# Weight pieces split in halves at fixed places of a step, and the first scores ahead of the first values

**Trace summary.** One profiled execution on the slowest core, in us unless ns is written; L12 is line 12 of the kernel. 1 busy time (PEld: TensorE's weight loads), 2 busy tenths in 40 slices (PEclk: granted clock), 3 DMA queues, 4 the chain that ended last, 5 costly groups with the idle time before them and its releaser, 6 DMA issues.

```text
span 550.8 us, 11985 instructions
## 1 busy us (share of the span) xinstructions
PE 503.6 (91%) x3223; PEld 419.3 (76%) x3224; DVE 296.1 (54%) x724; ACT 248.5 (45%) x660; POOL 177.6 (32%) x222
## 2 busy tenths in 40 slices
PE   4999999999419999999999999999999999999990
PEld 2888888887308787888888888887888888888870
DVE  2677888877617968743433333388533334333330
ACT  1567777767316848532323322277332323232320
POOL 6322565533640543512131312216221221213131
PEclk9999999999758999999999999999999999999996
DMA  7563222111248986512111121453212111211111
GB/s 261 189 222 115 96 80 69 60 50 63 85 117 310 334 257 217 158 29 29 28 23 25 29 29 29 129 176 97 29 29 30 29 29 29 29 28 24 25 19 19
DMA packets 27003, 49.86 MB, mean 91 GB/s; under 512 B 3296, under 2 KB 23904, under 8 KB 24928
## 3 DMA queue, kind: packets, MB, share of 16 engines
q1 hardware_dynamic: 17968, 32.18, 17.6%
q0 software_dynamic: 7296, 9.47, 10.4%
q10 hardware_dynamic: 1712, 7.88, 4.1%
HBM read 36.76 MB, written 12.75 MB: 90 GB/s over the span
## 4 chain that ended last, share of the span: by engine, by line
PE 84%; issue 5%; DMA 3%; POOL 2%; DVE 2%; ACT 0%; SPq 0%; DVEq 0%; POOLq 0%; ACTq 0%
PE ps_g L1110 20%; PE ps_u L1110 20%; PE ps_y L1126 13%; PE ps_t L1116 6%; PE ps_y L1125 5%; PE bank L574 3%; PE bank L583 3%; PE bank L606 2%; PE bank L634 2%; PE bank L565 2%; PE ps_s L599 2%; POOL expert_rows L408 2%; PE ps_x L1100 2%; DMA w_rest_s<-in_w_rest 1%; PE ps_s L591 1%
## 5 line engine op out<-in xcount | busy, mean ns | idle before, releaser
L1263 DVE TENSOR_TENSOR act_s<-silu,ps_u 128x512 f32<-128x512 f32 x76 | 52.1, 685 | 167.4 <-ACT silu L1187 167.4
L1187 ACT ACTIVATE silu<-ps_g 128x512 f32<-128x512 f32 x76 | 45.3, 596 | 186.5 <-PE ps_u L1110 186.5
L1126 PE MATMUL ps_y<-w_dn,a_hi 128*128 (+1 forms) x312 | 117.8, 406 | 1.0 <-DVE y_ring L1274 1.0
L1336 POOL CAST ids<-meta 128x1 int32 x39 | 17.7, 454 | 251.1 <-DVE y_ring L1274 225.6
L1320 POOL DMA_INDIRECT out<-y_out,ids x40 | 69.9, 1748 | 30.4 <-POOL y_out L1337 30.1
L1125 PE MATMUL ps_y<-w_dn,a_lo 128*128 (+1 forms) x273 | 79.6, 292 | 0.0
L1126 PEld LDWEIGHTS ps_y<-w_dn,a_hi 128*128 128x128 f32 x312 | 58.8, 188 | 11.4 <-issue 1.6
L1110 PE MATMUL ps_g<-w_hi,x_hi 128*128 128x512 f32 x152 | 62.4, 410 | 1.9 <-DVE x_lo L1258 1.8
L1110 PE MATMUL ps_u<-w_hi,x_hi 128*128 128x512 f32 x152 | 60.8, 400 | 0.0
L1110 PE MATMUL ps_u<-w_lo,x_hi 128*128 128x512 f32 x152 | 60.7, 399 | 0.0
L1110 PE MATMUL ps_g<-w_hi,x_lo 128*128 128x512 f32 x152 | 60.6, 399 | 0.0
(11 more groups left out here) (155 smaller groups left out, 891.3 us busy)
## 6 DMA issues: line engine op xcount, KB each, us to landing
raw<-in_w_experts SPq DMA_DIRECT2D x8, 2048.0 KB, 8.8
raw<-in_w_experts ACTq DMA_DIRECT2D x7, 1024.0 KB, 5.3
xb<-expert_rows SPq DMA_DIRECT2D x39, 129.0 KB
x_all<-in_x SPq DMA_DIRECT2D x16, 128.0 KB, 4.5
out<-x SPq DMA_DIRECT2D x16, 128.0 KB, 1.7
ctx_s<-in_ctx_t SPq DMA_DIRECT2D x15, 128.0 KB, 2.8
expert_rows<-pad_rows SPq DMA_DIRECT2D x8, 129.0 KB, 2.8
mask_s<-in_mask SPq DMA_DIRECT2D x8, 128.0 KB, 2.2
```

Of the source, the lines that this page charges most:

```text
L1126: ins = pe.matmul(ps_y2[:, :], a_hi[c][:, n, :], w, start=(k == 0), stop=(k == KI - 1))
L1187: act.activation(silu[c][:, :], ps_g[c][:, :], ACT.Silu).then_inc(silu_ok, 1)
L1263: dve.tensor_tensor(act_s[c][:, :], silu[c][:, :], ps_u[c][:, :], ALU.mult).then_inc(act_ok, 1)
```

**Old kernel.**

| what | before |
|---|---|
| time, median of three runs | 550.72 us (549.81 to 550.76) |
| the profiled execution's own time | 552.48 us |
| its span | 550.8 us |
| PE, DVE, ACT, POOL busy, share of the span | 91%, 54%, 45%, 32% |
| PE busy from 28 to 42 us, and from 70 to 84 us | 14.00 us, 13.33 us |
| first-stage normalisation on VectorE in step 6, without a piece | 0.40 us |

**Computes.**

```python
def block(x, ctx, mask):                       # x, ctx: 16 x 128 x 256
    q, k, v = norm(x) @ Wq + bq, ctx @ Wk + bk, ctx @ Wv + bv     # 8 heads of 32
    w = softmax(where(mask == 0, -1e10, q k^T / sqrt(32)))
    x = x + tanh(g_xattn) * ((w v) @ Wo + bo)
    h = norm(x)
    bids = sigmoid(h @ conf_w^T + conf_b) * wealth                 # 8 experts, 2 chosen
    y = sum over the two chosen experts of
        softmax(top bids) * ((silu(h @ gate^T) * (h @ up^T)) @ down^T)   # 256 -> 1024 -> 256
    return x + tanh(g_ffn) * y
```

**Modification.** Each piece of 128x1024 is rounded and split as two halves of 128x512. ScalarE rounds the first half ahead of `turned_1` and the second behind it. GpSimd splits the first half at the head of its step and the second when VectorE has finished `norm_2` of that step (`xn2_ok`). In the prologue the first batch's values move from ahead of the masks and queries to behind the first scores in step 0; the masks move behind the first queries; the queries' and keys' biases get a semaphore of their own; and the first `queries_keys` moves ahead of the statistics of batches 2 to 4. The first mask's load moves ahead of the value weights' load.

```diff
--- before.py
+++ after.py
@@ -258,7 +258,8 @@
      slot_ok, weigh, token_ok, pos_ok, counts_ps, dve_end) = (sem(n) for n in (
         "norm2", "var2", "pow2_ok", "xn2_ok", "x2t_ps", "x2t_ok", "z_ps", "ez_ok", "choice", "best_ok", "gap_ok",
         "oh_ok", "ratio_ok", "slot_ps", "slot_ok", "weigh", "token_ok", "pos_ok", "counts_ps", "dve_end"))
-    N_CONST = 3
+    N_CONST = 2
+    b_ld = sem("b_ld")
     CHOICE, WEIGH = 9, 8
 
     def is_row(b):
@@ -277,6 +278,11 @@
             eng.wait_ge(s, n)
 
     STEPS = range(0, B + 4)
+    half_hi, half_split = sem("half_hi"), sem("half_split")
+
+    def gu_half(i):
+
+        return [ap[:, i % 2 * (PIECE // 2):(i % 2 + 1) * (PIECE // 2)] for ap in gu_piece(0, i // 2)]
 
     def sync(sp):
         def load_x(b):
@@ -298,8 +304,8 @@
         sp.dma_start(wk_s, w_keys[:, :, 0:DM]).then_inc(wk_ld, 16)
         load_x(0)
         load_x(1)
+        load_mask(0)
         sp.dma_start(wv_s, w_rest[:, :, 0:DM]).then_inc(wv_ld, 16)
-        load_mask(0)
         sp.dma_start(w_rest_s[:, :, DM:2 * DM + E], w_rest[:, :, DM:2 * DM + E]).then_inc(const_ld, 16)
         load_ctx(1)
         load_x(2)
@@ -378,9 +384,13 @@
             pool.tensor_scalar(mask_b[:, q % 2, :, :], mask_s[:, q % 2, :, :], 0.0, -SHUT, ALU.is_equal, ALU.mult)\
                 .then_inc(mask_ok, 1)
 
-        def split_piece(i):
-            pool.wait_ge(gu_hi, i + 1)
-            rest_of_piece(pool, gu_piece(0, i), gu_split)
+        def split_half(i):
+            ready, done = ((half_hi, half_split), (gu_hi, gu_split))[i % 2]
+            pool.wait_ge(ready, i // 2 + 1)
+            if i % 2 == 1:
+                pool.wait_ge(half_split, i // 2 + 1)
+            src, hi, lo = gu_half(i)
+            pool.tensor_tensor(lo, src, hi.bitcast(F32), ALU.subtract).then_inc(done, 1)
 
         def rstd_1(q):
             pool.wait_ge(var1, q + 1)
@@ -421,7 +431,9 @@
 
         def step(k):
             if 5 <= k and k % 2 == 1 and (k - 5) // 2 < GU_PIECES:
-                split_piece((k - 5) // 2)
+                split_half(k - 5)
+                pool.wait_ge(xn2_ok, k - 1)
+                split_half(k - 4)
             if is_row(k - 1):
                 rstd_2(k - 1)
             if k % 2 == 0 and is_row(k + 4):
@@ -439,7 +451,7 @@
     def scalar(act):
         act.dma_start(ctx_s[:, 0, :, :], ctx_t[0, :, :, :]).then_inc(ctx_ld[0], 16)
         act.dma_start(wq_s, g["w_keys"].rearrange("(k p) n -> p k n", p=P)[:, :, DM:2 * DM]).then_inc(wq_ld, 16)
-        act.dma_start(b_cols[:, :], g["b_heads"]).then_inc(const_ld, 16)
+        act.dma_start(b_cols[:, :], g["b_heads"]).then_inc(b_ld, 16)
         act.dma_start(vectors_s[:, :], g["vectors"].partition_broadcast(P)).then_inc(const_ld, 16)
 
         def norm_1_turned(b):
@@ -489,16 +501,24 @@
             act.wait_ge(gap_ok, q + 1)
             act.activation(ratio[:, :], gap[:, :], ACT.Exp).then_inc(ratio_ok, 1)
 
+        def round_half(i):
+            src, hi, _ = gu_half(i)
+            act.activation(hi, src, ACT.Copy).then_inc((half_hi, gu_hi)[i % 2], 1)
+
+        norm_1_turned(0)
         act.wait_ge(const_ld, 16 * N_CONST)
         act.activation(tanh_g[:, :], gates, ACT.Tanh).then_inc(const_act, 1)
 
         def step(k):
+            rounds = 5 <= k and k % 2 == 1 and (k - 5) // 2 < GU_PIECES
+            if rounds:
+                if k == 5:
+                    act.wait_ge(gu_ld[0], 16)
+                round_half(k - 5)
             if is_row(k - 1):
                 turned_1(k - 1)
-            if 5 <= k and k % 2 == 1 and (k - 5) // 2 < GU_PIECES:
-                if k == 5:
-                    act.wait_ge(gu_ld[0], 16)
-                round_piece(act, gu_piece(0, (k - 5) // 2), gu_hi)
+            if rounds:
+                round_half(k - 4)
             if is_row(k - 1):
                 sums_turned(k - 1)
             if is_row(k):
@@ -518,9 +538,8 @@
             if front_pair(k) is not None:
                 ratios(front_pair(k))
 
+        norm_1_turned(1)
         values(0)
-        norm_1_turned(0)
-        norm_1_turned(1)
         for k in STEPS:
             step(k)
 
@@ -568,6 +587,8 @@
         def values(b):
             if b == 0:
                 pe.wait_ge(wv_ld, 16)
+            if b == 1:
+                pe.wait_ge(v_ok, 1)
             after(pe, t1_ok, b - 1)
             after(pe, ez_ok, b - 3)
             for kk in range(KD):
@@ -653,6 +674,8 @@
         def step(k):
             if is_row(k):
                 scores(k)
+            if k == 0:
+                values(0)
             if is_row(k + 1):
                 keys(k + 1)
             if k == 0:
@@ -690,12 +713,11 @@
                 weights_turned(k, 1, ps_t1, t1_ps)
 
         keys(0)
-        values(0)
-        pe.wait_ge(const_pool, 12)
-        masks(0)
         norm_1_turned(0)
         queries(0)
         norm_1_turned(1)
+        pe.wait_ge(const_pool, 12)
+        masks(0)
         for k in STEPS:
             step(k)
         pe.wait_ge(dve_end, 1)
@@ -876,22 +898,23 @@
         moments_1(1)
         variances_1(0)
         norm_1(0)
+        dve.wait_ge(b_ld, 16)
+        dve.tensor_scalar(bqk_c[:, :], b_cols[:, 0:2 * KD], ROOT, None, ALU.mult).then_inc(const_dve, 1)
         norm_1(1)
+        dve.wait_ge(const_dve, 1)
+        queries_keys(0)
         stats_1(2)
         moments_1(2)
-        dve.wait_ge(const_ld, 16 * N_CONST)
-        dve.tensor_scalar(bqk_c[:, :], b_cols[:, 0:2 * KD], ROOT, None, ALU.mult).then_inc(const_dve, 1)
         stats_1(3)
         moments_1(3)
         variances_1(1)
-        dve.wait_ge(const_dve, 1)
-        queries_keys(0)
         stats_1(4)
         moments_1(4)
 
         def biases():
             dve.wait_ge(bias_ps, 1)
             dve.wait_ge(bias_ok, 1)
+            dve.wait_ge(const_ld, 16 * N_CONST)
             dve.tensor_tensor(bias_f[:, 0:DM], ps_y, vectors_s[:, 0:DM], ALU.add).then_inc(const_dve, 1)
             dve.tensor_copy(bias_f[:, DM:NB], vectors_s[:, DM:NB]).then_inc(const_dve, 1)
             dve.wait_ge(const_dve, 3)
```

**Effect.** Run time went down by 0.61%.

The changed kernel took 547.95 us, the median of six runs (546.65 to 548.16); the kernel before took 550.64 us over six runs beside them (549.81 to 551.77). The ratio is 0.9939 with a 95% interval of 0.9922 to 0.9956, so 3.4 us less (2.4 to 4.3) by the ratio and 2.7 us by the medians.

A forecast was written before the change was run, and what follows sets the result against it. TensorE was taken to set the pace, idle only in four gaps before the output product: 0.65 + 0.67 + 0.67 + 0.70 = 2.7 us. With the start at 0 +- 0.7, 550.7 - 2.7 = 548.0 us, range 546.7 to 549.5.

The forecast's parts named there:

- The main cause: Four odd attention steps: halving GpSimd's 2.38 us subtraction ends VectorE's normalisation about 1.1 us earlier; TensorE's gaps go, 2.7 us.
- The mechanism: Four odd steps: attended values' scaling queues behind VectorE's 2.46 us normalisation; TensorE idles 0.65 to 0.70 us before output product.
- The second half's place: After VectorE normalised the rows: lies beside queries' eviction and a small tensor_scalar, which may wait half a microsecond before residual.
- ScalarE's price: Steps with a piece: ScalarE pays two rounds of some 0.6 us for one of 1.05, while TensorE transposes.
- The start: Prologue: first queries some 1.5 us earlier, but statistics and moved first values offset it; gain of 0 +- 0.7 us.
- Two feared costs of the start: Prologue: three statistics ahead of the first maxima; TensorE may run slowly for longer, after starting its unbroken work later.
- The slow running of TensorE: Prologue: slow clock costs 1.3 us, part of the strongest slower case at 552.0 us; chance of slower 0.05.

**Why the prediction was right, and where it missed.**

The prediction gave 548.0 us (546.7 to 549.5): 2.7 us less from the four steps with a weight piece, and nothing, give or take 0.7 us, from the start. Measured were 547.95 us, against 550.64 before. The main cause of the gain is the cut weight piece: it ended four stalls of VectorE early, and the four steps became 2.80 us shorter.

- **The main cause held.** The prediction said that GpSimd's 2.4 us subtraction held up VectorE's normalisation, that the scaling of the attended values queued behind it, and that TensorE stood 0.65 to 0.70 us idle four times. With the halves put alone into the old kernel, those gaps were gone, the four steps were 2.80 us shorter, and the time fell by 3.5 us (ratio 0.9937, interval 0.9918 to 0.9955).
- **The mechanism held.** With whole pieces, but VectorE scaling the attended values ahead of the stalled normalisation, the gaps were gone as well and the steps were 1.94 us shorter (ratio 0.9959). So most of the cost was the scaling's place in VectorE's queue, as GpSimd's work was the same. The scaling took 0.42 us beside GpSimd's running subtraction, while the tensor_scalar behind it ended only 0.15 us after GpSimd did. The Trainium skill, in "SBUF — State Buffer", section "Who interferes with whom", says that VectorE and GpSimd share a port pair held exclusively for a whole instruction, that a VectorE instruction with at most one SBUF input outside the 2-port modes does not contend, and that tensor_scalar is among those that can enter these modes. The traces agree: in the changed kernel the tensor_scalars beside a half were stretched (1.37 and 0.75 us instead of 0.40 and 0.22), while the queries' eviction, which reads its large input from PSUM, kept 0.67 us.
- **The second half's place held, nearly.** The prediction let it lie beside the queries' eviction with slack before the residual. With the second half straight behind the first, it held up the next tensor_scalar (1.22 us instead of 0.52), the residual came later, and the steps gained 2.17 instead of 2.80 us: by the profiled steps the fixed place is worth 0.63 us. The slack was a little short: in step 5 of the changed kernel the turning of the weights, which needs the residual, starts 0.30 us behind the rows' transposes (56.94 behind 56.64), where the kernel before had 0.22 (59.46 behind 59.24).
- **ScalarE's price held:** 0.62 and 0.63 us for the two rounds. In the four steps the timeline of the changed kernel marks no idle time of TensorE.
- **The start was mis-sized.** The prediction had the first queries come some 1.5 us earlier and the rest of the start take that back. With the start alone changed and whole pieces, VectorE began to evict the first queries at 11.70 us, against 15.00 to 15.14 in three profiles of the old prologue: 3.3 to 3.4 us earlier. The first values, now behind the first scores, took 1.13 us, and the scores of batch 1 still came 2.0 to 2.1 us earlier (19.74 against 21.73 to 21.88). That kernel took 1.4 us less than the one before (ratio 0.9975, interval 0.9961 to 0.9989).
- **The step that failed there** was taking one profile for the usual course: there VectorE could read the second row of x only at 8.85 us, while in the three others it began to at 6.17 to 6.54 us. In those the row was ready and TensorE, in its order, waited 2.9 to 3.4 us for the value weights, followed by 2.1 us of values and 1.06 us of masks. With TensorE's and ScalarE's order alone changed, the scores of batch 1 began at 20.28 us. Counted from the first read of that row, they came after 13.85 us in the profile that the prediction was read from, after 15.2 to 15.7 us in the three others, and after 13.6 to 13.9 us in three profiles with the new order. By this count nothing was the right term for the one late row, and an early row is worth 1.3 to 2.1 us; no profile shows the new order with a late row.
- **Two feared costs of the start were small.** Three batches' statistics do stand ahead of the first maxima and set when they began: 0.33 us behind the end of the first scores in the changed kernel and 0.65 us with the start alone, where the old order has 0.06 to 0.07. But from the first scores to those of batch 1 the timelines of both mark no idle time of TensorE. The slow running of TensorE cost some 0.6 us in the changed kernel: the first values took 1.17 us instead of 1.03, the first scores 1.24 instead of 0.73. The values had taken 2.07 us in the profile before, so that the first turnings, queries, masks, scores and values took 6.86 us together against 6.94, not the 1.3 us more that was feared.

That the medians are 2.7 us apart, as forecast, is partly chance. By the ratio the whole change gained 3.4 us (2.4 to 4.3), no more than the halves alone with 3.5, although the start alone gained 1.4. The two parts add up to 4.9 us by the times, or to 4.2 us with the steps' 2.8, which is above or at the edge of the whole's interval. So what the start adds to the halves in the timed runs stays open, and the order alone moved the scores by 1.5 us but the time by 0.7 (0 to 1.3). Two things blur it. From the maxima of step 12 to the end, where nothing was changed, the seven profiles took 439.7 to 441.0 us. And nine of the 29 runs of the kernel before beside the experiments took 552.2 to 552.9 us, near the 552.48 of its profiled run; whether the row landed late in them no run shows, as its landing is seen only in profiles.

**What to carry to other kernels.**

Where a long GpSimd operation stalls a VectorE one, look at what queues behind it in VectorE's order. Moving the instruction that the critical engine waits for ahead brought two thirds here (1.94 of 2.80 us by the profiled steps), and cutting the long operation and putting its second part beside work that does not stall brought all of it. An in-order engine should not meet a wait for a late load ahead of work whose inputs are there: changing that order alone brought batch 1's scores 1.45 to 1.6 us forward, though the time fell by only 0.7 us (0 to 1.3). And a landing time read from one profile is one sample, to be taken from several before a start is costed.

**What the runs showed of the hardware that was not expected.**

- Two GpSimd subtractions of 128x512 issued back to back let the waiting VectorE normalisation in between: it took 1.38 us, as with the halves apart (1.37), and GpSimd's two halves took 2.71 us together instead of 1.29 + 1.27.
- A normalisation that takes 0.40 us by itself ended 0.15 us after the GpSimd operation that held it, whether that was a whole piece (2.38 us against 2.46), a half (1.29 against 1.37) or a whole piece already running when the normalisation began (1.38 us). So only 0.15 us of its time was left when GpSimd was done.
- The same load of 128 KB, second of its kind in its queue, was first read by VectorE at 6.17, 6.36, 6.54 and 8.85 us in four profiles of one prologue. In the last three VectorE had been waiting for it.
